# A quantized feed-forward stage: rounded rows turned by DMA, the rounding constant shared by ScalarE and GpSimd

## The edit

TensorE no longer turns the rounded rows. SyncE issues DMA transfers with a transpose, from the rounded rows in SBUF to the turned tiles in SBUF: one of 128 x 512 for y and two of 128 x 1024 for the hidden rows of a tile, all bf16. The evictions fall away. The turned tiles have three buffers each. Of the hidden rows, GpSimd takes the constant off half 0 and ScalarE off half 1, between its rounding and its gelu. The first product uses three pairs of banks in turn, the second alternates between two banks. The y part of the pipeline runs one step further ahead, and the input rows are loaded two steps earlier, in 11 buffers.

```diff
-    RING = 4
-    XR = 9
+    RING = 6
+    OR = 4
+    XR = 11
+    TR = 3
...
-    yT = sb("yT", [P, 2, KT, P], BF16)
+    yT = sb("yT", [P, TR, KT, P], BF16)
...
-    hT = sb("hT", [P, 2, HT, P], BF16)
+    hT = sb("hT", [P, TR, HT, P], BF16)
...
-        for o in range(-4, NT + 3):
+        for o in range(-5, NT + 3):
             step(o)
...
+    def made_bank(n, e, q):
+        return bank[:, (n * NH + e) % 3 * NB + q, :]
...
+    def z_bank(n):
+        return bank[:, 6 + n % 2, :]
...
+        def turn_y(n):
+            sp.wait_ge(y_whole, n + 1)
+            if n >= TR:
+                sp.wait_ge(hid_made, (n - TR) * NH + NH)
+            sp.dma_start(yT[:, n % TR, :, :], y_q[:, n % 2, :], transpose=True).then_inc(yT_got[n % TR], 16)
+
+        def turn_hid(n, e):
+            sp.wait_ge(h_whole[e], n + 1)
+            if n >= TR:
+                sp.wait_ge(z_made, n - TR + 1)
+            sp.dma_start(hT[:, n % TR, 8 * e:8 * e + 8, :], hid_q[:, n % 2, half(e)], transpose=True).then_inc(hT_got[n % TR][e], 16)
+
+        def store(n):
+            sp.wait_ge(out_ready, n + 1)
+            sp.dma_start(rows(t["out"], n), out[:, n % OR, :]).then_inc(kept[n % OR], 16)
+
         def step(o):
...
+            x, a, c, n = (tile(o + k) for k in (7, 3, 0, -3))
+            if x is not None:
+                load(x)
+            if a is not None:
+                turn_y(a)
+            if c is not None:
+                turn_hid(c, 0)
+                turn_hid(c, 1)
             if n is not None:
...
+                store(n)
...
     @block.gpsimd
...
-        def whole(n, e):
-            pool.wait_ge(h_quant, n * NH + (e + 1))
+        def whole(n):
+            pool.wait_ge(h_quant, n * NH + 1)
             if n >= 2:
-                pool.wait_ge(h_turned, (n - 2) * NH + (e + 1))
-            nc.gpsimd.tensor_scalar(hid_q[:, n % 2, half(e)], hid[:, n % HR3, half(e)], MAGIC, None,
-                                    ALU.subtract).then_inc(h_whole, 1)
+                pool.wait_ge(hT_got[(n - 2) % TR][0], slot_count(n - 2))
+            nc.gpsimd.tensor_scalar(hid_q[:, n % 2, half(0)], hid[:, n % HR3, half(0)], MAGIC, None,
+                                    ALU.subtract).then_inc(h_whole[0], 1)
...
     @block.scalar
...
-        def turned(n, e):
-
-            act.wait_ge(h_turned, n * NH + (e + 1))
-            nc.scalar.copy(hT[:, n % 2, 8 * e:8 * e + 8, :].rearrange("p i s -> p (i s)"), turned_bank(e)).then_inc(hT_ready, 1)
+        def whole(n):
+            act.wait_ge(h_quant, n * NH + NH)
+            if n >= 2:
+                act.wait_ge(hT_got[(n - 2) % TR][1], slot_count(n - 2))
+            nc.scalar.activation(hid_q[:, n % 2, half(1)], hid[:, n % HR3, half(1)], ACT.Copy, bias=-MAGIC).then_inc(h_whole[1], 1)
...
         def step(o):
-            f, g, b, c, e = (tile(o + k) for k in (4, 3, 1, 0, -1))
+            f, g, b, c = (tile(o + k) for k in (5, 4, 1, 0))
             if c is not None:
                 quant(c, 0)
                 quant(c, 1)
             if g is not None:
                 quant_y(g)
+            if c is not None:
+                whole(c)
             if b is not None:
                 gelu(b, 0)
                 gelu(b, 1)
...
     @block.tensor
...
         def step(o):
-            a, b, e, d = (tile(o + k) for k in (2, 1, -1, -2))
+            b, d = tile(o + 1), tile(o - 2)
             if b is not None:
                 first(b, 0)
                 first(b, 1)
...
             if d is not None:
...
+                second(d)
```

More of the change, by code:

```diff
@@ L1224, in ffn @@
     x1 = sb("x1_in", [P, XR, DM])
-    out = sb("out_rows", [P, RING, DM])
+    out = sb("out_rows", [P, OR, DM])
     y = sb("y", [P, 2, DM])
@@ L1228, in ffn @@
     y_q = sb("y_q", [P, 2, DM], BF16)
-    yT = sb("yT", [P, 2, KT, P], BF16)
+    yT = sb("yT", [P, TR, KT, P], BF16)
     hid = sb("hid", [P, HR3, HID])
     hid_q = sb("hid_q", [P, 2, HID], BF16)
-    hT = sb("hT", [P, 2, HT, P], BF16)
+    hT = sb("hT", [P, TR, HT, P], BF16)
     top = sb("top", [P, RING, 3])
     h_top = sb("h_top", [P, RING, 5])
-    ident_b = sb("ident_h", [P, P], BF16)
     root = sb("root", [P, 3, NT])
@@ L1240, in ffn @@
     x_got = [sem(f"f_xg{i}") for i in range(XR)]
-    kept = [sem(f"f_k{i}") for i in range(RING)]
+    kept = [sem(f"f_k{i}") for i in range(OR)]
+    yT_got = [sem(f"yT_got{i}") for i in range(TR)]
+    hT_got = [[sem(f"hT_got{i}_{e}") for e in range(NH)] for i in range(TR)]
     root_done, root_step = sem("f_root_done"), sem("f_root_step")
[L1243 to L1247, removed]
+    y_ready, y_step, y_quant, y_whole = sem("y_ready"), sem("y_step"), sem("y_quant"), sem("y_whole")
+    hid_made, hid_ready, gelu_done, h_maxed, h_step, h_quant = (
+        sem("hid_made"), sem("hid_ready"), sem("gelu_done"), sem("h_maxed"), sem("h_step"), sem("h_quant"))
+    h_whole = [sem("h_whole0"), sem("h_whole1")]
     z_made, z_ready, out_ready = sem("z_made"), sem("z_ready"), sem("out_ready")
@@ L1264, in half, with made_banks, slot_count @@
         return slice(e * HALF, (e + 1) * HALF)
[L1266 to L1272, removed]
+    def made_bank(n, e, q):
+        return bank[:, (n * NH + e) % 3 * NB + q, :]
+    def made_banks(n, e):
+        first = (n * NH + e) % 3 * NB
+        return bank[:, first:first + NB, :].rearrange("p q c -> p (q c)")
+    def z_bank(n):
+        return bank[:, 6 + n % 2, :]
+    def slot_count(n):
+        return 16 * (n // TR + 1)
     @block.sync
@@ L1279, in load @@
             sp.dma_start(x1[:, n % XR, :], rows(t["x1"], n)).then_inc(x_got[n % XR], 16)
-        def step(o):
-            n = tile(o + 5)
-            if n is not None:
[L1284 to L1288, removed]
+        def turn_y(n):
[11 more added lines that the diff above has]
+            sp.dma_start(rows(t["out"], n), out[:, n % OR, :]).then_inc(kept[n % OR], 16)
+        def step(o):
+            x, a, c, n = (tile(o + k) for k in (7, 3, 0, -3))
[6 more added lines that the diff above has]
+                turn_hid(c, 1)
+            if n is not None:
+                store(n)
         load(0)
+        load(1)
         pipeline(step)
-        for q in range(RING):
-            sp.wait_ge(kept[q], 16 * (NT // RING))
+        for q in range(OR):
+            sp.wait_ge(kept[q], 16 * (NT // OR))
     @block.gpsimd
@@ L1298, in whole_y @@
             if n >= 2:
-                pool.wait_ge(y_turned, n - 1)
+                pool.wait_ge(yT_got[(n - 2) % TR], slot_count(n - 2))
             nc.gpsimd.tensor_scalar(y_q[:, n % 2, :], y_m[:, n % 2, :], MAGIC, None, ALU.subtract).then_inc(y_whole, 1)
-        def whole(n, e):
-            pool.wait_ge(h_quant, n * NH + (e + 1))
+        def whole(n):
+            pool.wait_ge(h_quant, n * NH + 1)
             if n >= 2:
-                pool.wait_ge(h_turned, (n - 2) * NH + (e + 1))
-            nc.gpsimd.tensor_scalar(hid_q[:, n % 2, half(e)], hid[:, n % HR3, half(e)], MAGIC, None,
-                                    ALU.subtract).then_inc(h_whole, 1)
+                pool.wait_ge(hT_got[(n - 2) % TR][0], slot_count(n - 2))
+            nc.gpsimd.tensor_scalar(hid_q[:, n % 2, half(0)], hid[:, n % HR3, half(0)], MAGIC, None,
+                                    ALU.subtract).then_inc(h_whole[0], 1)
         def add(n):
             pool.wait_ge(z_ready, n + 1)
-            if n >= RING:
-                pool.wait_ge(kept[n % RING], n // RING * 16)
-            nc.gpsimd.tensor_tensor(out[:, n % RING, :], z[:, n % 2, :], x1[:, n % XR, :], ALU.add).then_inc(out_ready, 1)
+            if n >= OR:
+                pool.wait_ge(kept[n % OR], n // OR * 16)
+            nc.gpsimd.tensor_tensor(out[:, n % OR, :], z[:, n % 2, :], x1[:, n % XR, :], ALU.add).then_inc(out_ready, 1)
         def step(o):
-            a, c, n = tile(o + 2), tile(o), tile(o - 3)
+            a, c, n = tile(o + 3), tile(o), tile(o - 3)
             if a is not None:
@@ L1319, in step @@
             if c is not None:
-                whole(c, 0)
-                whole(c, 1)
+                whole(c)
             if n is not None:
@@ L1329, in _ @@
         nc.vector.tensor_scalar(v, w["moments"][:, :, 1], EPS, None, ALU.add).then_inc(root_step, 1)
-        nc.vector.tensor_copy(ident_b[:, :], ident[:, :]).then_inc(root_step, 1)
         dve.wait_ge(root_done, 1)
         nc.vector.reciprocal(r, q).then_inc(root_step, 1)
+        dve.wait_ge(root_step, 2)
+        nc.vector.tensor_tensor(r, v, r, ALU.mult).then_inc(root_step, 1)
         dve.wait_ge(root_step, 3)
-        nc.vector.tensor_tensor(r, v, r, ALU.mult).then_inc(root_step, 1)
+        nc.vector.tensor_tensor(r, r, q, ALU.add).then_inc(root_step, 1)
         dve.wait_ge(root_step, 4)
-        nc.vector.tensor_tensor(r, r, q, ALU.add).then_inc(root_step, 1)
+        nc.vector.tensor_scalar(r, r, 0.5, None, ALU.mult).then_inc(root_step, 1)
         dve.wait_ge(root_step, 5)
-        nc.vector.tensor_scalar(r, r, 0.5, None, ALU.mult).then_inc(root_step, 1)
```

(41 more changed lines are left out.)

## The program it belongs to

```python
def activation_quant(x):
    scale = 127.0 / clip(max(abs(x), axis=-1, keepdims=True), 1e-05, None)
    return clip(round(x * scale), -128, 127) / scale
def weight_quant(w):
    scale = clip(mean(abs(w), axis=-1, keepdims=True), 1e-05, None)
    return clip(round(w / scale), -1, 1), scale.T
def bitlinear(x, w):
    x_q = activation_quant(x)
    w_q, scale = weight_quant(w)
    return einsum('bsd,hd->bsh', x_q, w_q) * scale
...
x = x + tanh(g_xattn[0]) * attention(layernorm(x), ctx_512, ...)     # x: (32, 112, 512) float32
h = gelu_tanh(bitlinear(layernorm(x), w1))                           # w1: (2048, 512)
x = x + tanh(g_ffn[0]) * bitlinear(h, w2)                            # w2: (512, 2048)
```

## Baseline

| What | Value |
|---|---|
| Time of the profiled execution | 2160.73 us |
| Its span on the core | 2158.9 us |
| Mean granted TensorE clock | 0.989 |
| Busy over the whole span: PE, DVE, ACT, POOL | 96%, 73%, 52%, 78% |
| ACT evicting hT (L1423), each of 56 | 1011 ns |
| DVE evicting yT (L1377), each of 28 | 415 ns |
| PE turning hid_q (L1475), 448 blocks | 34.0 us busy |
| DMA queue q1 from 1925 to 2159 us | 12.32 MB, 15.6% of 16 engines |

### One profiled run, no edit

The page is one execution under the profiler, slowest core; times in us unless marked ns, Lnnn a source line. Parts: engine busy times, 40 slices in busy tenths (PEclk is TensorE's granted clock), DMA queues, the critical chain, the costliest instruction groups (busy, mean ns, idle before and its releaser), DMA issues. The chain is left out here.

```text
span 2158.9 us, 34753 instructions
## 1 busy us (share of the span) xinstructions
PE 2071.6 (96%) x11091; PEld 1623.8 (75%) x11120; DVE 1573.6 (73%) x3435; ACT 1127.6 (52%) x2623; POOL 1684.8 (78%) x1400
## 2 busy tenths in 40 slices
PE   5999999999999999699999999999999999969998
PEld 4667676766777677589989999889999899945554
DVE  7887788787877777566766666667666766659885
ACT  3343223323222222566666666666666666659996
POOL 3446777777766665789899898898989898739998
PEclk9999999999999999899999999999999999989999
DMA  4211323333322211624211212111122112011221
GB/s 134 69 52 66 110 92 107 97 105 98 102 85 88 71 60 40 200 68 145 57 53 40 62 44 57 50 53 52 41 60 53 48 44 58 20 54 54 65 69 45
DMA packets 146182, 154.69 MB, mean 72 GB/s; under 512 B 85562, under 2 KB 116820, under 8 KB 145108
## 3 DMA queue, kind: packets, MB, share of 16 engines
q1 hardware_dynamic: 143892, 144.09, 22.2%
q0 software_dynamic: 2112, 8.39, 1.2%
HBM read 95.81 MB, written 56.63 MB: 71 GB/s over the span
## 5 line engine op out<-in xcount | busy, mean ns | idle before, releaser
L957 POOL TENSOR_SCALAR probs<-probs,r_sum 112x375 f32<-112x375 f32 x512 | 631.1, 1241 | 109.7 <-DVE r_sum L1139 109.4
L463 POOL TENSOR_TENSOR rope<-rope,rope_sin 128x448 f32<-128x448 f32 x384 | 449.9, 1187 | 298.5 <-DVE rope_sin L735 232.1
L1133 DVE TENSOR_REDUCE neg_max<-bank 112x1 f32<-112x375 f32 x512 | 278.2, 543 | 160.0 <-PE bank L1003 157.8
L1092 ACT CAST pT<-bank 125x336 fp32r<-125x336 f32 x512 | 225.8, 441 | 241.4 <-PE bank L1011 240.8
L1144 DVE TENSOR_TENSOR pT<-bank,pT 125x336 fp32r<-125x336 f32 x512 | 256.0, 500 | 98.0 <-ACT pT L1092 93.9
L1084 ACT ACTIVATE probs<-bank,neg_max 112x375 f32<-112x375 f32 x512 | 297.8, 582 | 41.9 <-DVE neg_max L1133 27.5
L732 DVE TENSOR_TENSOR rope<-bank,cos_q_sb 128x448 f32<-128x448 f32 x384 | 236.5, 616 | 60.7 <-PE bank L471 60.6
L1011 PE MATMUL bank<-ident,probs 112*125 112x112 f32 x1536 | 247.4, 270 | 2.7 <-DVE pT L1144 2.6
L1011 PEld LDWEIGHTS bank<-ident,probs 112*125 112x125 f32 x1536 | 241.0, 189 | 5.3 <-POOL probs L957 4.4
L610 ACT CAST q_high<-bank 128x448 fp32r<-128x448 f32 x128 | 68.0, 531 | 283.9 <-PE bank L471 283.7
L469 PE MATMUL bank<-xT,WqT 128*128 128x448 f32 x512 | 200.5, 392 | 13.4 <-DVE xT L678 7.0
(11 more groups left out here) (135 smaller groups left out, 4681.1 us busy)
## 6 DMA issues: line engine op xcount, KB each, us to landing
absorbed_scratch<-absorbed SPq DMA_DIRECT2D x128, 224.0 KB, 2.1
s_then_weights_then_keys<-absorbed_scratch SPq DMA_DIRECT2D x128, 224.0 KB, 2.8
s_then_weights_then_keys<-in_L_ffn_w SPq DMA_DIRECT2D x8, 1024.0 KB, 5.4
wvo_scratch<-wvo_parts SPq DMA_DIRECT2D x16, 512.0 KB, 2.9
Wvo<-wvo_scratch POOLq DMA_DIRECT2D x4, 2048.0 KB, 9.7
s_then_weights_then_keys<-in_x SPq DMA_DIRECT2D x32, 224.0 KB, 2.6
x_rows<-in_x SPq DMA_DIRECT2D x28, 256.0 KB, 4.4
x_scratch<-x_rows SPq DMA_DIRECT2D x28, 256.0 KB, 2.1
```

The costliest lines, as they stand in the source:

```text
L463: nc.gpsimd.tensor_tensor(rope[:, v % RS, j, :], rope[:, v % RS, j, :], rope_sin[:, j, :], ALU.add).then_inc(summed, 1)
L957: nc.gpsimd.tensor_scalar(probs[:, m % PR, :], probs[:, m % PR, :], r_sum[:, 1, m % CH:m % CH + 1], None, ALU.mult).then_inc(scaled, 1)
L1092: nc.scalar.copy(pT[:, n % 2, 0, :, u, :], probs_out(m)).then_inc(p_high, 1)
L1133: nc.vector.tensor_reduce(neg_max[:, m % CH:m % CH + 1], score_in(m), AX.X, ALU.max, negate=True).then_inc(maxed, 1)
```

## Forecast, written ahead of the run

The prediction took a loop of ScalarE and VectorE, 7.85 us a tile against 8.1, as the new limit: 0.25 us over 26 tiles gives 6.5 us, start cost and shorter last tile cancelling, so 2,155 us, range 2,138 to 2,290.

## Measured

The kernel needs nearly the same time, 0.44% less.

The changed kernel takes 2152.14 us (median of 6 runs, 2147.74 to 2153.82) against 2161.09 us for the kernel before (median of 6, 2158.98 to 2162.46). The ratio is 0.9956, 95% interval 0.9945 to 0.9968: 0.44% faster, about 9 us. The profiled execution took 2148.78 us, with a span of 2147.0 us.

The account below looks back on a forecast made before the run.

Parts of the forecast that it names:

- a loop between ScalarE and VectorE: Feed-forward stage: new limit once GpSimd is relieved, 6.8 us without the eviction plus 1.05 for the subtraction, 7.85 us a tile.
- That even gain: Feed-forward stage: each tile gains 8.1 - 7.85 = 0.25 us, over 26 tiles 6.5 us.
- The start: Start of the feed-forward pipeline: the turn by DMA costs 1 to 2 us there.
- The end: Last tile: being shorter, it gives back as much as the start costs, 1 to 2 us.
- a 256 B packet at 38 ns: DMA transfers: 2,560 packets a tile take 6.1 us on 16 engines, 7.4 us with loads and stores, just under the loop.
- The risk of 2,310 us: DMA transfers: a turned packet costs twice a plain one, engines need 13.5 us a tile; chance of slower overall 0.36.

## Review

### Why the prediction was right

The forecast was 2,155 us with a chance of 0.52 for faster; the kernel took 2152.14 us against 2161.09 before. The direction and the mechanism held; several terms were mis-sized, and some of these errors offset one another (see the sum).

**The main cause.** Before, two engines stood side by side in the feed-forward stage: GpSimd needed 8.17 us a tile (busy for 145 of 145 us) and TensorE 8.03 (144 of 145). ScalarE was busy for 133, so that one more pass of a microsecond fills it. The change takes work from all three engines at once: one 2.77 us pass from GpSimd, 20 transposes from TensorE, two evictions from ScalarE. One part alone finds the next limit directly behind the first. With the turn by DMA alone (GpSimd takes the constant off both halves) GpSimd stayed at 8.18 us a tile and the kernel took 2158.38 us, 2.5 us less than 2160.84 before; with the split alone (ScalarE takes it off one half, TensorE still turns the rows) ScalarE and TensorE were both busy for 145 of 145 us, at 8.05 us a tile, and it took 2162.4 us. Together they bring the tile to 7.69 us and the kernel to 2152.14 us.

**What stopped the gain at 9 us.** The forecast named a loop between ScalarE and VectorE: rounding, subtraction, gelu, maximum, reciprocal, and the next rounding. It is the new limit. The forecast put this loop at 7.85 us a tile; the trace after shows 7.69. The subtraction adds 0.94 us from its start to the next pass and not 1.05, and the maximum starts 1.08 us after the gelu and not 1.16. That the loop, and no amount of work, sets the pace is shown by the kernel with the subtraction moved behind the gelu: same instructions, tiles at 6.96 us, 2130.73 us in all. The first tiles of the kernel before show the same (start, duration, instruction, idle before, in us):

```profile
1925.71 2.19 ACT L1413 ACTIVATE hid<-hid,h_top 128x1024 f32<-128x1024 f32 x2 [1.40 <-DVE h_top L1373]
...
1932.44 2.19 ACT L1413 ACTIVATE hid<-hid,h_top 128x1024 f32<-128x1024 f32 x2 [1.34 <-DVE h_top L1373]
```

Before GpSimd and TensorE were full, its roundings began at 1925.71 and 1932.44 us, 6.73 apart; after, at 1925.13 and 1932.82, 7.69 apart. The 0.96 us between them is the subtraction. Two more kernels bear this out: with the subtraction behind the gelu the first two roundings are 6.74 us apart, and with the split alone, where no row is turned by DMA, 7.68. TensorE's clock has no part in the gain of a tile: from 1940 to 2120 us both profiles show a granted clock of 1.00, its upper level of 2.4 GHz.

**The sum.** From the first rounding of hidden rows to the last the kernel before took 215.4 us, the one after 206.2: 9.2 us for 27 steps, where the forecast had 0.25 us for each of 26, 6.5 in all. That even gain was the term furthest off: too small where the pipeline is full, too large at its start, and the two errors offset each other in part, which is luck. The first three steps are 2.2 us longer than before (23.1 against 20.9), since the loop with the subtraction is slower than the kernel before while its engines are not yet full. The next 21 gain 8.9 (161.5 against 170.4), 0.42 each, and the last three, where y work runs out, gain 2.5 (21.65 against 24.14). The start is 1.0 us longer (from the stage's first ScalarE instruction to the first rounding, 17.2 before and 18.2 after), against 1 to 2 in the forecast for the turn by DMA; one more step of y work ahead of it is part of that, and the two were not separated. The end, from the last rounding to the end of the span, is shorter by 2.1 us (17.75 to 15.67), against 1 to 2. That is 10.4 us for the stage by the two profiles; the medians differ by 9.0, and the rest lies within what single executions differ by (2147.74 to 2153.82 for the kernel after).

**The transfers.** The forecast priced a 256 B packet at 38 ns, 6.1 us a tile on 16 engines. It took that for the price of small packets, but its row gives the mean over all packets of the attention stage, 630 B each, some 3,400 of the 24,340 being larger than 512 B. So it put the DMA engines just under the loop at 7.4 us of 7.85. By the estimate from the profile after, such a packet took 22.8 ns: 2,560 of them are 3.6 us, and with 1.3 us for loads and stores the engines are busy for 4.9 of 7.69 us, which is the 63.9% of the profile. The risk of 2,310 us, and the upper half of a range to 2,290, came from that unknown price. Per byte a turned packet costs more than the large plain ones: 256 B in 22.8 ns is 11 GB/s an engine, where the loads and stores of the kernel before moved 1.8 KB in 88 ns, 21 GB/s. How much of that is the turning and how much the size of the packet is not shown: the attention stage's plain packets of 630 B in the mean moved at 17 GB/s, and no run here has plain ones of 256 B. The Trainium skill, Advanced Engine Details and Errata, section X-Bar Transpose (TRN2), says that such transfers are as fast as regular ones and expects 350 to 400 GB/s a core; the trace does not agree, as 16 engines at 22.8 ns a packet would make 180 GB/s, and the measurement decides.

**The split.** ScalarE does in 1.04 us the pass that takes GpSimd 2.77, so moving it was cheap; putting it ahead of the gelu was not. The Trainium skill, ScalarE: Activation LUTs, section What ACT_TABLE_LOAD costs, gives 186 ns plus 0.833 ns a column for a pass with immediate scale and bias, by which 1,024 columns would take an estimated 1.04 us, and says that neighbouring passes overlap by about 93 ns. The trace agrees with both: 1045 ns, and 0.94 us from start to start. With the overlap counted, ScalarE's passes in the kernel with the split alone come to 8.05 us a tile, not to the 8.5 I had added up for that kernel.

**The banks.** The forecast gave the third pair of PSUM banks for the first product no share, and it has none here: with two pairs instead of three the changed kernel took 2152.37 us, against 2152.14.

### What to carry to other kernels

When two engines are full to within a few per cent, taking work from one gives little or nothing (2.5 and 0 us here); count what each would need alone, and then look for the loop through two engines that their waits had hidden. A pass that is moved to an engine with spare time goes where nobody waits for what follows it: here the place alone was worth 21 us. Compare a loop's length in the first tiles, where no engine is full yet, to find it before the change.

### What the runs showed that I had not expected

A DMA with a transpose from SBUF to SBUF, of bf16 rows, cost an estimated 22.8 ns of an engine for each packet of some 256 B; in the run with the subtraction behind the gelu, where the engines were fuller, the same sum gives 22.6 ns (74.5% of 16 engines for 120 us, 50,787 packets, 46,435 of them small). The turn of 128 x 1024 took 3.2 us from issue to landing and that of 128 x 512 2.9 us (medians), and a step's worth of slack hid both: at a tile of 6.96 us, with the DMA engines at 75%, TensorE had no idle time in 120 us.

At the end of the kernel after, TensorE waited 3.59 us for VectorE; its granted clock was 0.62 in the last 2 us of the wait, a mean of its two levels, and then 0.50, the lower level of 1.2 GHz, and the 16 matmuls of a second product took 6.21 us instead of 3.62. The time did not hang on it, since the last product waited 0.47 us beyond the end of those matmuls for its turned rows.
